# Expert results scattered by token and pick: the place rides in each row, and the last stage loads contiguous blocks

## The edit

A row of `xs` grows from 256 to 257 floats. The last column holds the place of the row's result, 4 x token + pick behind 8192 spill rows, in a new DRAM tensor `ys`. ScalarE writes the place of pick 0 into the column with each block; GpSimd scatters pick 0 of the four token tiles, then waits until a tile's scatter has landed, adds 1 to its column, scatters pick 1, and so on. The buffer of a block is handed on by `block_sent`, after all scatters of the block have landed. In the loop VectorE takes the places of a pair out of the loaded rows (rows that no token fills get a spill row, by a maximum), and GpSimd stores the two result tiles by indirect transfers to `ys`. In the tail the DMA queue of SyncE loads the picks of a token tile as one block of 128 x 4 x 256 floats, up to four tiles ahead, and also stores the outputs.

```diff
+ROW = D + 1
+SPILL = TILE_MAX * P
...
-            pattern = sb("pattern", [P, D], until=phase)
+            pattern = sb("pattern", [P, ROW], until=phase)
...
-        xt = sb("xt", [P, XTS, 2, D])
+        xt = sb("xt", [P, XTS, 2, ROW])
...
-        XR = sb("XR", [P, 2, BT, D])
+        XR = sb("XR", [P, 2, BT, ROW])
...
-        first = sb("first", [P, 3, EXPERTS])
+        first = sb("first", [P, 4, EXPERTS])
+        where = sb("where", [P, DUOS, 2], I32)
...
-        scattered = tuple(sem[f"scattered{b}"] for b in range(ROUTED))
+        scattered = tuple(sem[f"scattered{t}"] for t in range(BT))
...
-                sp.dma_start(xs_tiles[:, at(j, count)], pattern[:].unsqueeze(1).broadcast_to([P, count, D])
+                sp.dma_start(xs_tiles[:, at(j, count)], pattern[:].unsqueeze(1).broadcast_to([P, count, ROW])
...
             def load_tiles(p):
                 w(sp, sem["turned"], p - XTS + 1)
+                w(sp, sem["where_ready"], p - XTS + 1)
                 for z in range(2):
                     sp.dma_start(xt[:, p % XTS, z], xs[bass.ds(row_of(2 * p + z), P), :]).then_inc(xt_loaded[p % XTS], 16)
 
             sp.wait_ge(sem["table_ready"], 1)
-            for b in range(ROUTED):
-                sp.wait_ge(scattered[b], 16 * BT * TOPK)
+            for t in range(BT):
+                sp.wait_ge(scattered[t], 16 * TOPK * ROUTED)
             for p in range(DUOS):
                 load_tiles(p)
-            for t in range(RTILES):
+
+            picks = ys[SPILL:SPILL + RTOK * TOPK].rearrange("(t p k) d -> p t k d", p=P, k=TOPK)
+
+            def load_picks(t):
+                w(sp, sem["picks_added"], t - GOT + 1)
+                sp.dma_start(got[t % GOT][:], picks[:, t]).then_inc(got_in[t % GOT], 16)
+
+            def store_out(t):
                 sp.wait_ge(sem["picks_added"], t + 1)
                 sp.dma_start(ov[:, t], Hb[:, t]).then_inc(sem["out_stored"], 16)
+
+            for n in range(YTS):
+                sp.wait_ge(y_stored[n], 32 * len(range(n, DUOS, YTS)))
+            for t in range(RTILES):
+                load_picks(t)
+                if t >= GOT:
+                    store_out(t - GOT)
+            for t in range(RTILES - GOT, RTILES):
+                store_out(t)
...
             def scatter(b):
                 pool.wait_ge(sem["slots_ready"], b + 1)
-                pool.wait_ge(sem["xf_ready"], BT * (b + 1))
-                for t in range(BT):
-                    for k in range(TOPK):
+                pool.wait_ge(sem["xf_ready"], (BT + 1) * (b + 1))
+                for k in range(TOPK):
+                    for t in range(BT):
+                        if k > 0:
+                            pool.wait_ge(scattered[t], 16 * (TOPK * b + k))
+                            name = XR[:, b % 2, t, D:ROW]
+                            pool.tensor_scalar(name, name, 1.0, None, ALU.add).then_inc(sem["renamed"], 1)
+                            pool.wait_ge(sem["renamed"], BT * ((TOPK - 1) * b + k - 1) + t + 1)
                         pool.indirect_dma_start(
                             out=xs, out_offset=bass.IndirectOffsetOnAxis(ap=index[:, b, t, k:k + 1], axis=0),
-                            in_=XR[:, b % 2, t], in_offset=None).then_inc(scattered[b], 16)
+                            in_=XR[:, b % 2, t], in_offset=None).then_inc(scattered[t], 16)
+                if b + 2 < NBLK:
+                    for t in range(BT):
+                        pool.wait_ge(scattered[t], 16 * TOPK * (b + 1))
+                    pool.sem_inc(sem["block_sent"], 1)
...
             for p in range(DUOS):
+                pool.wait_ge(sem["where_ready"], p + 1)
                 pool.wait_ge(sem["y_ready"], p + 1)
-                for z, stored in enumerate((y_stored, odd_stored)):
-                    i = WORDS + 2 * p + z
-                    row = pool.value_load(table[0:1, i:i + 1], min_val=0, max_val=SLOTS + (SPARE - 1) * P)
-                    pool.dma_start(xs[bass.ds(row, P), :], tile_y[:, p % YTS, z]).then_inc(stored[p % YTS], 16)
-            for n in range(YTS):
-                pool.wait_ge(y_stored[n], 16 * len(range(n, DUOS, YTS)))
-                pool.wait_ge(odd_stored[n], 16 * len(range(n, DUOS, YTS)))
-            for t in range(RTILES):
-                w(pool, sem["picks_added"], t - GOT + 1)
-                for k in range(TOPK):
+                for z in range(2):
                     pool.indirect_dma_start(
-                        out=got[t % GOT][:, k], out_offset=None, in_=xs,
-                        in_offset=bass.IndirectOffsetOnAxis(ap=index[:, t // BT, t % BT, k:k + 1], axis=0)
-                        ).then_inc(got_in[t % GOT], 16)
+                        out=ys, out_offset=bass.IndirectOffsetOnAxis(ap=where[:, p, z:z + 1], axis=0),
+                        in_=tile_y[:, p % YTS, z], in_offset=None).then_inc(y_stored[p % YTS], 16)
...
                 if b >= 2:
-                    act.wait_ge(scattered[b - 2], 16 * BT * TOPK)
+                    act.wait_ge(sem["block_sent"], b - 1)
+                if b < ROUTED:
+                    act.activation(XR[:, b % 2, :, D:ROW], first[:, 3, BT * b:BT * b + BT].unsqueeze(2), ACT.Identity
+                                   ).then_inc(sem["xf_ready"], 1)
                 for t in range(BT):
-                    act.activation(XR[:, b % 2, t], Hb[:, BT * b + t], ACT.Identity, scale=root3[:, 0, 0, t:t + 1],
+                    act.activation(XR[:, b % 2, t, 0:D], Hb[:, BT * b + t], ACT.Identity, scale=root3[:, 0, 0, t:t + 1],
...
                 act.wait_ge(sem["y_done"], p + 1)
-                w(act, y_stored[p % YTS], 16 * (p // YTS))
-                w(act, odd_stored[p % YTS], 16 * (p // YTS))
+                w(act, y_stored[p % YTS], 32 * (p // YTS))
...
-                act.wait_ge(got_in[t % GOT], 16 * TOPK * (t // GOT + 1))
+                act.wait_ge(got_in[t % GOT], 16 * (t // GOT + 1))
...
+            def tile_index(p):
+                dve.wait_ge(xt_loaded[p % XTS], 32 * (p // XTS + 1))
+                dve.scalar_tensor_tensor(out=where[:, p], in0=first[:, 3, RTILES:RTILES + 2], scalar=float(2 * P * p),
+                                         in1=xt[:, p % XTS, :, D], op0=ALU.add, op1=ALU.max
+                                         ).then_inc(sem["where_ready"], 1)
...
+            tile_index(0)
+            tile_index(1)
             for p in range(DUOS):
                 tile_product(p)
                 if p + 2 < DUOS:
                     tile_rest(p + 2)
+                    tile_index(p + 2)
...
-    route = np.zeros((P, 3, EXPERTS), np.float32)
+    route = np.zeros((P, 4, EXPERTS), np.float32)
+    route[:, 3, 0:RTILES] = SPILL + TOPK * (P * np.arange(RTILES)[None, :] + tile[:, None])
+    route[:, 3, RTILES:RTILES + 2] = P * np.arange(2)[None, :] + tile[:, None]
...
-    xs = nc.dram_tensor("xs", (SLOTS + SPARE * P, D), F32).ap()
-    build(nc, xs=xs, out=result, **aps)
+    xs = nc.dram_tensor("xs", (SLOTS + SPARE * P, ROW), F32).ap()
+    ys = nc.dram_tensor("ys", (SPILL + RTOK * TOPK, D), F32).ap()
+    build(nc, xs=xs, ys=ys, out=result, **aps)
```

More of the change, by code:

```diff
@@ L84 @@
 xfT_done xfT_copied xfT_low gate_high gate_low gateT_done gateT_copied gate_done gate_max gate_shift gate_exp top_ready keys_set replaced picked
-sum_ready combine_ready masked ranked slot_part counted slots_ready gates_ready scattered0 scattered1 scattered2
+sum_ready combine_ready masked ranked slot_part counted slots_ready gates_ready scattered0 scattered1 scattered2 scattered3
 tile_part tile_turned table_ready
-ffn_loaded staged0 staged1 staged2 staged3 staged4 w_high w_low w_mid w_late pattern_set ones16_set prefilled
+ffn_loaded staged0 staged1 staged2 staged3 staged4 w_high w_low w_mid w_late  ones16_set prefilled
 sh_h_done sh_silu sh_prod sh_high sh_low sh_out_done sh_acc
 xt_loaded0 xt_loaded1 xt_loaded2 turned x_high x_low h_done silu_done hid_ready hT_done hid_high hid_low y_done y_ready
-y_stored0 y_stored1 y_stored2 odd_stored0 odd_stored1 odd_stored2 got0 got1 got2 got3 picks_scaled pick_part picks_added out_stored
+y_stored0 y_stored1 y_stored2 where_ready renamed block_sent got0 got1 got2 got3 picks_scaled pick_part picks_added out_stored
 """.split()
@@ L95, in build @@
           wqkT, wvT, woT, ls1_rows, n1w, n1b, n2w, n2b, w1T, b1, w2T, b2_rows, ls2_rows,
-          gateT, expertsT, before_me, route, word_places, xs, out):
+          gateT, expertsT, before_me, route, word_places, xs, ys, out):
     with ExitStack() as ctx:
@@ L180, in build @@
             halo_band = sb("halo_band", [HALO, 2, 2, NT, P], F32R, phase)
-            sb("between", [P, 3142 - 512 - 2560], until=phase)
+            sb("between", [P, 3142 - 512 - 2560 - 1], until=phase)
             x1 = sb("x1", [P, 2, NT, D], until=phase)
@@ L282, in build @@
         y_stored = tuple(sem[f"y_stored{n}"] for n in range(YTS))
-        odd_stored = tuple(sem[f"odd_stored{n}"] for n in range(YTS))
```

(12 more changed lines are left out.)

## What the kernel has to compute

```python
def reference(x, scharr, ...):                     # x: (8, 3, 256, 256)
    h = edge_map(x, scharr)                        # gray, 3x3 Scharr pair, |.|, mean: (8, 256, 256)
    h = h + attention_block(layernorm(h))          # 16 heads of 16, causal window 125, FFN of 1024
    xf = layernorm(h).reshape(-1, 256)             # 2048 tokens
    probs = softmax(xf @ gate_w.T)                 # 16 experts
    top_w, top_idx = top_k(probs, 4)
    top_w = top_w / sum(top_w)
    combine = zeros((T, 16)).at[rows, top_idx].set(top_w)
    act = silu(einsum("td,ehd->teh", xf, w1)) * einsum("td,ehd->teh", xf, w3)      # hidden 128
    eout = einsum("teh,edh->ted", act, w2)
    moe = einsum("ted,te->td", eout, combine)
    shared = silu(xf @ sw1.T) * (xf @ sw3.T) @ sw2.T
    return h + (moe + shared).reshape(h.shape)
```

## Where the time went without the edit

| | |
|---|---|
| median of 3 runs | 700.99 us (699.24 to 704.71) |
| the profiled execution: its time, and the span of its trace | 706.0 us, 703.7 us |
| busy: TensorE, VectorE, ScalarE, GpSimd | 86%, 68%, 54%, 48% |
| row scatter, issue to landing (median of 48) | 2.4 us |
| start and length of the last row scatter | 509.20 us, 0.96 us |
| tile load, tile store (128 KB), issue to landing | 2.2 us, 2.2 us |
| pick gather, issue to landing (median of 48) | 2.8 us |
| first and last pick gather issued | 631.57 us, 693.00 us |
| last VectorE operation ends | 699.6 us |

### Profiler output for the unedited kernel

One profiled execution on the slowest core, in us unless ns is written; L12 is line 12 of the kernel. 1 busy time (PEld: TensorE's weight loads), 2 busy tenths in 40 slices (PEclk: granted clock), 3 DMA queues, 4 the chain that ended last, 5 costly groups with the idle time before them and its releaser, 6 DMA issues.

```text
span 703.7 us, 13474 instructions
## 1 busy us (share of the span) xinstructions
PE 608.3 (86%) x3883; PEld 469.0 (67%) x3883; DVE 478.6 (68%) x1167; ACT 376.7 (54%) x1015; POOL 338.8 (48%) x316
## 2 busy tenths in 40 slices
PE   1478988989899898998997979889799999999892
PEld 0355665746657566575665968778579999987772
DVE  4446768679686896869874647575885555448885
ACT  3144545546455374554757567672555666544553
POOL 3471442715436263312364655747752333337773
PEclk9788999989999899899999999999999999999996
DMA  3310807135080440714001203415234555423443
GB/s 114 89 46 25 269 1 251 44 124 170 1 289 2 161 130 1 246 45 149 0 1 29 86 0 114 139 62 182 105 106 143 178 171 180 146 73 113 128 130 110
DMA packets 58925, 76.61 MB, mean 109 GB/s; under 512 B 7016, under 2 KB 50936, under 8 KB 58616
## 3 DMA queue, kind: packets, MB, share of 16 engines
q1 hardware_dynamic: 51192, 54.98, 25.0%
q0 software_dynamic: 7680, 20.98, 8.7%
HBM read 31.75 MB, written 44.04 MB: 108 GB/s over the span
## 4 chain that ended last, share of the span: by engine, by line
PE 42%; DVE 27%; ACT 11%; issue 10%; POOL 5%; DMA 3%; DVEq 0%; SPq 0%; ACTq 0%; POOLq 0%
PE bank L591 18%; PE bank L601 5%; POOL picked L577 5%; PE bank L635 4%; PE bank L699 4%; ACT prob L1051 3%; DVE root L1306 3%; PE bank L715 3%; DVE negmax L1393 2%; DVE root L1309 2%; PE bank L904 2%; PE bank L656 2%; DVE root L1311 2%; DVE pT L1399 2%; DMA picked<-xs,index 2%
## 5 line engine op out<-in xcount | busy, mean ns | idle before, releaser
L1051 ACT ACTIVATE prob<-bank,negmax 128x128 f32<-128x128 f32 (+1 forms) x256 | 105.0, 426 | 65.1 <-DVE negmax L1393 64.9
L699 PE MATMUL bank<-idf,prob 128*128 128x128 f32 x384 | 64.8, 293 | 14.7 <-ACT prob L1051 14.7
L1399 DVE COPY pT<-bank 128x512 f32<-128x512 f32 x96 | 65.5, 682 | 12.5 <-PE bank L699 12.5
L1393 DVE TENSOR_REDUCE negmax<-bank 128x2 f32<-128x512 f32 (+1 forms) x96 | 64.7, 680 | 3.8 <-PE bank L690 3.1
L570 POOL DMA_DIRECT2D xs<-tile_y x64 | 34.7, 541 | 67.2 <-issue 67.2
L553 POOL DMA_INDIRECT xs<-XR,index x48 | 48.4, 1009 | 30.1 <-DVE index L1587 16.4
L699 PEld LDWEIGHTS bank<-idf,prob 128*128 128x128 f32 x384 | 42.0, 144 | 28.6 <-ACT prob L1051 19.3
L450 POOL TENSOR_TENSOR qkr<-rcos,rsin 128x512 f32<-128x512 f32 x16 | 20.3, 1270 | 84.5 <-DVE rsin L1359 84.5
L690 PEld LDWEIGHTS bank<-QKT 64*128 64x128 f32 x256 | 35.4, 185 | 32.6 <-issue 32.6
L577 POOL DMA_INDIRECT picked<-xs,index x48 | 48.3, 1007 | 16.8 <-issue 15.0
L1051 ACT ACTIVATION_READ_ACCUMULATOR prob<-bank,negmax 128x1 f32 x256 | 54.0, 211 | 0.0
(11 more groups left out here) (206 smaller groups left out, 1657.6 us busy)
## 6 DMA issues: line engine op xcount, KB each, us to landing
xs<-pattern SPq DMA_DIRECT2D x6, 4224.0 KB, 14.7
xt<-xs SPq DMA_DIRECT2D x64, 128.0 KB, 2.2
xs<-tile_y POOLq DMA_DIRECT2D x64, 128.0 KB, 2.2
staged<-in_expertsT SPq DMA_DIRECT2D x17, 384.0 KB, 3.9
xin<-in_x SPq DMA_DIRECT2D x24, 256.0 KB, 7.1
result<-Hb SPq DMA_DIRECT2D x16, 128.0 KB, 2.0
xs<-pattern SPq DMA_DIRECT2D x1, 1280.0 KB, 11.2
w<-in_w1T SPq DMA_DIRECT2D x1, 1024.0 KB, 4.9
```

The costliest lines, as they stand in the source:

```text
L699: mm = pe.transpose(TP[n % 2][:, q * P:q * P + P], prob[:, n % 2, q * P:q * P + P], idf[:])
L1051: a = act.activation(prob[:, n % 2, h * keys:h * keys + keys], S[k][:, h * keys:h * keys + keys], ACT.Exp, bias=negmax[:, u, n, h:h + 1], ...
L1393: dve.tensor_reduce(negmax[:, u, n, 0:heads], S[k][:].rearrange("p (h k) -> p h k", h=heads), AX.X, ALU.max, negate=True).then_inc(sem["ne ...
L1399: dve.tensor_copy(pT[:, n // 3 % 2, 4 * (n % 3):4 * (n % 3) + 4], TP[n % 2][:].rearrange("p (q k) -> p q k", q=4)).then_inc(sem["pT_copied ...
```

## Timing with the edit

New time over old: 1.0048, so close to no change.

The changed kernel takes 707.20 us (median of 19 runs, 704.91 to 711.86), the kernel before, in as many runs beside it, 705.63 us: ratio 1.0048, 95% interval 1.0024 to 1.0071. In a second measurement, further down, the ratio was 1.0019 (0.9992 to 1.0045). All ratios, and from here on the medians of the kernel before, leave out its slow runs (those over 1.5% above its fastest); the ratios are not exactly the quotients of the medians. So the change makes the kernel slower by some 0.2 to 0.5 per cent, or by nothing; the gain that was forecast did not come.

The account below looks back on a forecast made before the run. The prediction saw GpSimd's gathers holding back VectorE and so TensorE in the tail, and the scatters ahead of the loop as the added cost. Sum: 701 - 8 (tail) + 3 (later loop start) = 696 us, range 688 to 706.

Parts of the forecast that it names:

- The tail: After the last expert pair: pick steps fall from 5.3 to 4.5 or 4.6 us, last pick saves 1 to 1.5; 8 us taken.
- The loop itself: In the loop: two indirect stores cost about 2.5 us of GpSimd, under the pair's 3.05 us of TensorE; nothing lost.
- The increment: Scatters ahead of the loop: each one-column increment on GpSimd costs an estimated 0.35 us, so a block grows by 4.2 us.
- so the loop starts 2 to 4 us later: Ahead of the loop: last landing moves from 512.6 to about 522, first tile's load to 524.5; 3 us in the sum.
- fits too: In the loop: the small index operation added on VectorE fits, at no cost.
- The rival of the prediction: Ahead of the loop: increments of 0.7 us or more, second normalisation waits, loop 13 us late, 706 us; no own chance given.
- The other worry: In the prefill: rows of 1028 instead of 1024 bytes could add to the rival's loss; no size given.
- The outcome that was held likeliest: Whole kernel: a time within 1% of the kernel before, chance 0.45; faster by over 1% 0.38, slower 0.17.

## Afterwards

### Why the prediction was wrong

**The main cause.** The change pays 11.7 us ahead of the loop's end and gets 8.9 us back in the tail, each counted from a fixed point of the trace. It pays because GpSimd now runs an increment ahead of 12 of a block's 16 scatters (one every 1.60 us instead of 1.27) and drains the second block (waits until all its scatters have landed) before it starts the third; the loop's first load waits for the last of these scatters, and TensorE stood 8.8 us for that load, where in the kernel before it waited for none. With increments, drains and the late index operation (VectorE's first reading of the places, which stood behind a dense addition) all taken out, the loop ended 182.7 us after the first index, where the kernel before takes 181.9 and the changed one 193.6, and the kernel took 696.02 us against 706.14 (ratio 0.9882, 0.9818 to 0.9946). With increments and drains put into the kernel before, its loop ended 7.9 us later and it took 714.01 us against 706.30 (ratio 1.0082, 1.0048 to 1.0116).

**The tail: right.** The forecast was 8 us, seven from steps of 5.3 us that shrink to 4.5 or 4.6, and one to one and a half at the last pick. The steps became 4.51 us, the last pick's wait went, and the tail fell from 78.0 to 69.1 us.

**The loop itself: right.** Two indirect stores per pair were to fit under TensorE's time. They do: in the changed kernel the stretch from the fourth pair's transposes to the loop's end took 91.8 us, in the kernel before 91.7.

**The increment: right in size.** It was estimated at 0.35 us, without a row to take it from; the spacing of the scatters went from 1.27 to 1.60, so 0.33.

**The step that failed** is "so the loop starts 2 to 4 us later", the term of 3 us in the sum. The loop's first transposes came 9.0 us later, and its end 11.7. The mechanism was the right one; the term was mis-sized in four places:

- The last scatter was to land about 82 us after the first one was issued; it landed 85.4 after it (522.66 - 437.30). Counted from the first scatter, the last one was issued 13.1 us later than in the kernel before. The scatters of the second and of the third block took 4.4 and 5.4 us longer (4.2 was forecast for a block), and the gap between the two blocks grew by 1.8 (3.7 instead of 1.9); without GpSimd's drain the first tile came 2.3 us earlier. The last 1.5 us the forecast could not see: the second block's index came that much later, since TensorE's granted clock was 0.59 in a stretch ahead of it where the kernel before had 1.00. Why it fell there stays open.
- From that landing to the first tile the forecast had 2.5 us; it took 4.4 (522.66 to 527.02), since SyncE reads two table words and issues two loads before the pair is there.
- The 9 us in which TensorE waited took its clock: at a granted 0.50 the transposes and the dense product behind them took 3.5 us, against 2.8 in the kernel before: 0.7 us more. (In the 2.8 stands a wait of 0.8 us for VectorE; without it and at 1.00, in the changed kernel without increments, they took 2.1.)
- The place of the small index operation in VectorE's program was not looked at. The forecast's "fits too" is true of its length, 0.15 us; but the fourth pair's load needs the first pair's places read, and that operation stood behind a dense addition. TensorE waited 1.3 us for that load, and with the operation moved ahead the loop ended 1.4 us earlier.

These four are 7.2 of the 8.7 us by which the term was short (3.2, 1.9, 0.7 and 1.4). Another 1.0 is the forecast's own: its first load, at 524.5, stands 4.0 us behind the first transposes of the kernel before (520.53), and the sum took 3. What the last half microsecond is stays open.

**What the increments cost, and what they didn't.** Without them alone the loop ended 187.7 us after the first index: 5.9 of the 11.7 are theirs. Of the rest, 1.4 us was still the wait for the fourth pair's load; the other part showed at no load: GpSimd's weight operations, still 3 us late from the drain, met a VectorE operation at its start, which took 3.96 us instead of 1.49, and TensorE waited 2.8 us for it. So the parts don't simply add: the drain's share is 2.3 to 2.6 us while the increments are there, and with the increments gone it shows as this collision, which was gone too when the drain was taken out with them (that operation then took 1.59 us).

**The rival of the prediction** had a block's normalisation wait for the scatters and 13 us lost, at 0.7 us or more per increment. The loss came close to it with half that price, by the drain and by what stood behind the chain, and without the normalisation waiting: ScalarE wrote the next rows into the first block's buffer 28.9 us after the first index, in the kernel before 27.3, and went to them from its operation before without a wait. The difference is that of TensorE's clock ahead of the second index, and it stood in the kernel without increments too. The other worry, rows of 1028 bytes, did not show as a cost of their landing: landings of the prefill went from 14.7 to 18.9 us and of the scatters from 2.4 to 3.1, but the kernel without increments, drains and late index operation keeps the long rows, and its loop ended only 0.8 us later than that of the kernel before. Whether the long rows have to do with the fall of the clock, which showed in every trace that has them and in no other, no run separates.

**The level.** Part of the miss in microseconds is the reference: the kernel before was given as 700.99 us from 3 runs and is 705.63 over 19. The forecast ratio was 0.993; the measured one is 1.0048. The outcome that was held likeliest, a time within 1% of the kernel before, did come, but by luck: as 8.9 us gained against 11.7 lost, and not as 8 against 3.

### What to carry to other kernels

A chain that is made serial is to be followed to its end: what starts only when it is over, in which order the engines stand there, and what else they hold back, since the price per link (here 0.33 us, rightly estimated) answers only a part of the question. A small operation that releases a buffer belongs right behind the event it waits for, whatever its length. Where executions differ by more than the change is worth, stretches of two traces are compared from a common event inside the kernel, not from the start of the span.

### What the runs showed of the hardware

One VectorE operation can be held through several GpSimd operations in a row. The changed kernel with waits of ScalarE in place of GpSimd's drain shows it plainest: a copy of 16 columns that takes 0.18 us in the trace of the changed kernel. GpSimd first, then VectorE:

```profile
521.30 1.30 POOL L578 DMA_INDIRECT xs<-XR,index  x1 [0.28 <-POOL XR L576]
522.63 7.07 POOL L565 TENSOR_TENSOR W<-staged,W 128x768 fp32r<-128x768 f32 x4
```

```profile
522.01 7.73 DVE L1573 COPY keys<-top 128x16 f32<-128x16 f32 x1
```

It began at 522.01 during GpSimd's scatter and ended at 529.74, as GpSimd's fourth weight operation did (529.70). Meanwhile TensorE waited for its first tile anyway, until 528.58. The Trainium skill's page "SBUF — State Buffer", section "SBUF: two separate sides", says that VectorE and GpSimd share a pair of ports by an exclusive lock, held for a whole instruction. The trace agrees that the loser stands still, but here it stood through four instructions of 1.77 us, not one.

TensorE's clock fell to its lower level within the 9 us of its wait for the first tile (granted 0.74 from 515 to 527 us, 0.50 from 527 to 531), and from 531 to 545 it was back at 1.00. Behind a wait of 2.3 us, ahead of the second block's index, it fell in six traces (granted 0.59 to 0.67 over the 4.2 us looked at) and stayed at 1.00 in two.
